# Unread matmuls around the output projection of a state-space chunk

## The edit

A matmul of the identity with the second half of `x0`, whose result nothing reads, is put at these places of TensorE's program: one ahead of each output projection but the last, after its wait for the gate branch `z`; two behind each; two at the end of each of the steps 0, 1 and 2 of the first chunk; and two at the end of each of the steps 5, 6, 7, 10 and 11 of the last chunk. That is 21 + 6 + 10 = 37 matmuls of 128 x 128 by 128 x 512 in float32. They write `bank[1]`, in the last chunk's steps `bank[0]`. They signal no semaphore.

```diff
--- before.py
+++ after.py
@@ -84,6 +84,8 @@
     ("u", "u", "u"), ("p",), (), (), ("p",), (), (), ("u", ("lost",), "u"))
 
 
+UNREAD_FIRST = {0: 2, 1: 2, 2: 2}
+UNREAD_LAST = {5: 2, 6: 2, 7: 2, 10: 2, 11: 2}
 EARLY_PE = {3: "mean", 6: "var", 9: "spread", 12: "logits"}
 EARLY_POOL = {7: "power"}
 EARLY_ACT = {5: "square", 8: "weights0", 10: "weights1", 12: "tokens", 14: "exp"}
@@ -1183,7 +1185,7 @@
                     s.cc[i % CC_RING], 16)
 
 
-def mamba_tensor(pe, m, s, k, bank, y_ps, c_ps, rest_of_norm, scaled, early):
+def mamba_tensor(pe, m, s, k, still, bank, y_ps, c_ps, rest_of_norm, scaled, early):
 
     def project(kk, piece, h=None, part=None):
 
@@ -1244,7 +1246,15 @@
                 mm = pe.matmul(bank[i], m.wdt[:, i * P:(i + 1) * P], m.dtr[:], start=True, stop=True)
             mm.then_inc(s.d_ps, 1)
 
+    def unread(ps, times):
+
+        for _ in range(times):
+            pe.matmul(ps, k.ident[:], still, start=True, stop=True)
+
     def out_proj(kk):
+        if kk < LAST:
+            pe.wait_ge(s.z, min(kk + 2, LAST + 1))
+            unread(bank[1], 1)
         pe.wait_ge(s.wo, 16 * (kk // CHUNKS) + 16)
         pe.wait_ge(s.z, min(kk + 2, LAST + 1))
         pe.wait_ge(s.gate, kk + 1)
@@ -1312,10 +1322,16 @@
                 elif item[0] == "out":
                     if kk:
                         out_proj(kk - 1)
+                        unread(bank[1], 2)
                 elif kk < LAST:
                     project(kk + 1, *item)
+            if kk == 0 and n in UNREAD_FIRST:
+                pe.wait_ge(s.z, 1)
+                unread(bank[1], UNREAD_FIRST[n])
             if kk == LAST and n in EARLY_PE:
                 early[EARLY_PE[n]]()
+            if kk == LAST and n in UNREAD_LAST:
+                unread(bank[0], UNREAD_LAST[n])
     for items in PE_ORDER:
         for item in items:
             if isinstance(item, int) and item < 0:
@@ -1917,7 +1933,7 @@
                         "spread": lambda: ln_spread(pe, l, k, ln, EARLY, c),
                         "logits": early_logits}
 
-            last_output = mamba_tensor(pe, m, s, k, bank, y_ps, c_ps, rest_of_norm,
+            last_output = mamba_tensor(pe, m, s, k, x0[:, T:SEQ], bank, y_ps, c_ps, rest_of_norm,
                                        lambda: pe.wait_ge(l.out, norm_done(0, CHUNKS - 1)), early_norm(0))
 
             pe.wait_ge(s.pd, len(DVE_STEPS))
```

## What the kernel has to compute

```python
for i in range(nl):                      # 4 layers
    h = _rms(x, norm_w[i])
    xi, z = jnp.split(einsum(h, W_in[i]), 2)         # 2 x 256 channels
    xc = _silu(conv_b[i] + causal convolution of xi with 4 taps)
    delta, Bm, Cm = jnp.split(einsum(xc, W_x[i]), [64, 80])
    delta = softplus(einsum(delta, W_dt[i]) + b_dt[i])
    deltaA = jnp.exp(delta[..., None] * A)           # 16 states
    BX = (delta * xc)[..., None] * Bm[:, :, None, :]
    hs = associative_scan(combine, (deltaA, BX), axis=1)
    y = jnp.einsum('bldn,bln->bld', hs, Cm) + D[i] * xc
    x = x + jnp.einsum('bld,ed->ble', y * _silu(z), W_out[i])
```

## Where the time went without the edit

| | |
|---|---|
| times, three runs | 714.63, 725.0, 766.16 us; median 725.0 |
| profiled execution | 718.18 us; span of the slowest core 716.4 us |
| spans of the 8 cores | 696.2 to 716.4 us |
| granted clock of the cores, mean | 0.933 to 0.968 |
| TensorE matmul busy | 644.3 us (90%), 2008 records |
| VectorE busy | 594.4 us (83%) |
| ScalarE busy | 440.0 us (61%) |
| GpSimd busy | 564.7 us (79%) |
| DMA | 55.49 MB, 77 GB/s |

### One profiled run, no edit

One profiled execution on the slowest core, in us unless ns is written; L12 is line 12 of the kernel. 1 busy time (PEld: TensorE's weight loads), 2 busy tenths in 40 slices (PEclk: granted clock), 3 DMA queues, 4 the chain that ended last, 5 costly groups with the idle time before them and its releaser, 6 DMA issues. The chain is left out here.

```text
span 716.4 us, 6802 instructions; the slowest of 8 cores (696.2 to 716.4 us)
## 1 busy us (share of the span) xinstructions
PE 644.3 (90%) x2008; PEld 345.5 (48%) x2008; DVE 594.4 (83%) x651; ACT 440.0 (61%) x715; POOL 564.7 (79%) x253
## 2 busy tenths in 40 slices
PE   7559989998998898998998999689899999999998
PEld 3224334334333333433433433234577777678877
DVE  2279999998999999999999999998577785583245
ACT  1555855764685585695585686552587776263186
POOL 2079899998989999999999999984588898431066
PEclk9959998997999999999999999979899999975599
DMA  6175665446277452558451554420110100000000
GB/s 171 36 153 83 132 134 89 97 83 123 81 108 161 99 102 47 147 116 138 84 147 33 140 98 111 105 59 9 67 43 29 61 0 1 1 0 1 0 1 8
DMA packets 30408, 55.49 MB, mean 77 GB/s; under 512 B 4748, under 2 KB 6156, under 8 KB 30372
## 3 DMA queue, kind: packets, MB, share of 16 engines
q1 hardware_dynamic: 29508, 53.80, 36.2%
q10 hardware_dynamic: 864, 1.26, 0.6%
HBM read 54.39 MB, written 0.66 MB: 77 GB/s over the span
## 5 line engine op out<-in xcount | busy, mean ns | idle before, releaser
L1650 POOL TENSOR_TENSOR m_bx<-m_u,m_bb 128x1024 f32<-128x1024 f32 (+1 forms) x104 | 295.3, 2863 | 24.0 <-DVE m_u L1511 22.1
L1402 ACT ACTIVATE m_a_ps<-m_delta,m_aneg 128x512 f32<-128x512 f32 x256 | 172.4, 684 | 107.2 <-DVE m_h L1539 105.1
L1276 PE MATMUL m_y_ps<-m_pd,ident 128*128 128x512 f32 x352 | 178.8, 637 | 15.4 <-ACT m_y_ps L1414 15.4
L1539 DVE TENSOR_TENSOR_SCAN m_h<-m_a_ps,m_carry,m_bx 128x512 f32<-128x512 f32 x128 | 155.4, 1262 | 0.0
L1539 DVE TENSOR_TENSOR_SCAN m_h<-m_a_ps,m_bx 128x512 f32<-128x512 f32 x128 | 148.0, 1204 | 0.7 <-ACT m_a_ps L1402 0.7
L550 POOL TENSOR_TENSOR f_gl<-f_g,f_gh 128x1024 fp32r<-128x1024 f32 (+1 forms) x48 | 103.7, 2175 | 32.9 <-ACT f_gh L528 32.3
L1276 PEld LDWEIGHTS m_y_ps<-m_pd,ident 128*128 128x128 f32 x352 | 66.5, 198 | 99.1 <-issue 76.9
L1550 DVE TENSOR_TENSOR m_pd<-m_h,m_c_ps 128x1024 f32<-128x1024 f32 x88 | 105.9, 1204 | 2.4 <-DVE m_h L1539 1.8
L1660 POOL TENSOR_TENSOR m_pq<-m_h,m_cc 128x1024 f32<-128x1024 f32 x40 | 94.1, 2358 | 0.8 <-DVE m_h L1539 0.8
L1276 PE MATMUL m_y_ps<-m_pq,ident 128*128 128x512 f32 x160 | 79.6, 621 | 2.1 <-POOL m_pq L1660 2.1
L523 ACT ACTIVATE f_g<-f_h_ps,f_bias 128x512 f32<-128x512 f32 (+1 forms) x96 | 54.2, 610 | 35.7 <-PE f_h_ps L414 34.2
(11 more groups left out here) (225 smaller groups left out, 939.8 us busy)
## 6 DMA issues: line engine op xcount, KB each, us to landing
m_bb<-rows SPq DMA_DIRECT2D x128, 256.0 KB, 6.2
m_cc<-rows SPq DMA_DIRECT2D x40, 256.0 KB, 7.7
f_w<-in_ew SPq DMA_DIRECT2D x8, 512.0 KB, 4.3
m_cw<-in_cw SPq DMA_DIRECT2D x3, 512.0 KB, 8.3
m_wp<-in_wp SPq DMA_DIRECT2D x3, 386.5 KB, 7.2
a_w<-in_aw SPq DMA_DIRECT2D x1, 538.0 KB, 5.6
x<-in_x SPq DMA_DIRECT2D x2, 256.0 KB, 5.8
m_cw<-in_cw ACTq DMA_DIRECT2D x1, 512.0 KB, 8.4
```

Of the source, the lines that this page charges most:

```text
L1276: mm = pe.matmul(y_ps[:, h, :], k.ident[:], p[:, h, :], start=False, stop=(at == STATES), skip_group_check=True)
L1402: act.activation(a_ps[:, i % A_BANKS, :], m.delta[:, kk % CHUNKS, h, :], ACT.Exp, scale=m.aneg[:, h * STATES + n:h * STATES + n + 1]).then ...
L1539: dve.tensor_tensor_scan(m.h[:, g % H_RING, h, :], a_ps[:, (HALVES * g + h) % A_BANKS, :], m.bx[:, g % BX_RING, h, :], 0.0 if first else m ...
L1650: pool.tensor_tensor(m.bx[:, slot:slot + w], u, bb, ALU.mult).then_inc(s.bx, 1)
```

## Expected

VectorE was taken to bound the kernel where the change acts, with TensorE late after gaps at chunk boundaries. The sum 718.2 - 5.5 (boundaries) - 2 (first chunk) gave about 711 us; the forecast was 712, range 702 to 724 us.

## On the chip

Change in run time: -0.48%.

The kernel with the change takes 716.1 us (median of 20 runs), the kernel before 718.98 us (median of 20). The ratio is 0.9952, with a 95% interval of 0.9928 to 0.9975: faster by about 3.5 us by the ratio (2.9 us between the two medians), where the prediction's sum took 7.5 us off the profiled time. The first three runs of before, with their median of 725.0 us, had lain high: over 20 runs it is 6 us lower.

What follows compares the result with a forecast made beforehand.

Steps and rivals of the forecast that it cites:

- The clock falls because TensorE idles at the boundary, and filling those 2.7 us holds it: Around a chunk's output projection: TensorE's clock is low after idling 0.84 and 1.88 us; unread matmuls there would hold 1.00.
- The unread matmuls are nearly free there: Around the output projection: one ahead and two behind take 3.0 us in 2.72 us of idle time; VectorE has the path.
- About 5.5 us back at the boundaries: At three chunk boundaries: core 3 gets back 3.5 + 1.6 + 0.4 us if the clock holds at 1.00.
- 2 us more from the first chunk: First chunk, clock 0.73 in 40 to 60 us: its six unread matmuls may give 2 us more.
- Nothing to at most 1 us in the last chunk: Last chunk, 440 to 480 us: ten matmuls give nothing to at most 1 us, and could cost as much.
- What happens after 620 us is a matter of how the stretches fall: After 500 us nothing changes directly; cores 3 and 6 stay last through a low clock after 620 us, left to chance.
- The time of 712 us: Whole kernel: 712 us forecast, from a sum of about 711 us, range 702 to 724 us.
- The chance of 0.36 for a gain of over 2%: Whole kernel: faster by over 2% was given 0.36, within 2% 0.59, slower by over 2% 0.05.

## Looking back

### Why the prediction was right in its main mechanism and twice too large

The main cause of the outcome: the 21 unread matmuls around the output projections keep TensorE's granted clock at 1.00 where a chunk begins, so that VectorE, which bounds the state space, no longer waits there. From its first to its last scan it took 449.3 us in the mean of the eight cores before and 445.2 us after. With those 21 matmuls alone it took 445.4 us, with the other 16, of the first and the last chunk, alone 448.6 us. In the four kernels with the 21 matmuls none of 32 profiled cores had a low clock between 100 and 440 us; in the four without them 25 of 32 had, and the other seven, with no low clock, took 444.3 to 445.4 us for the scans. The time of those 21 alone, 717.29 us, does not stand clear of the noise (ratio 0.9982, interval to 1.0009); with two idle gaps of the attention filled as well it is 704.49 us, against 708.67 us with these gaps filled and no change. With the whole change the slowest core became 3.5 us faster (ratio 0.9952), and the mean span over all cores went down by as much, from 707.0 us (12 runs) to 703.5 us (13 runs).

**The clock falls because TensorE idles at the boundary, and filling those 2.7 us holds it: right.** Before, four records of a product took 3.12 and 3.78 us behind the gaps and VectorE waited up to 3.0 us for the spreading of the norm's factors; after, the records take 1.98 us, that wait is gone, and no core has a clock below 1.00 in any stretch from 60 to 500 us. The gaps alone do not fix where it falls: before, core 1 stood for the same 0.84 and 1.88 us, its records behind them took 1.98 us, and its clock was 1.00 at every boundary up to 440 us. The section "HAM oscillation — how this bites in real kernels" of "TensorE: Matmul & The Clock Gate" in the Trainium skill tells of a kernel in which a wait that comes back in each tile makes the clock fall each time anew. The trace before agrees in part: core 3 had 0.83, 0.74 and 0.91 in the stretches of three boundaries, and 1.00 in those that begin at 220, 340 and 400 us.

**The unread matmuls are nearly free there: right.** The three at a boundary fill 0.84 us wholly and 1.88 us down to 0.16 us. On undisturbed cores the chunks behind the first two boundaries take 57.1 and 55.5 us with them and without them.

**About 5.5 us back at the boundaries: right for the core it was read from, too much for the kernel.** This is the first step that failed. Core 3 had lost 1.7, 3.7 and 0.5 us in the chunks behind three boundaries, 5.9 us in all, and needed 451.2 us for its scans. But it was one of the four worst of eight: core 1 had 445.4 us and nothing to win at a boundary. In the mean of the eight cores the boundaries gave back 3.8 us and the last chunk 0.3 us, 4.1 us in all. And the core that ends last after the change is another one. It reached its first scan 4 us later than core 3 had before (48.3 against 44.3 us), so of 6.4 us won in the scans and 0.9 us behind them 3.2 us were left between the two profiled spans.

**2 us more from the first chunk: wrong.** This is the second step that failed: the term measured 0.0 us. The low clock between 40 and 60 us (0.73 on core 3) was not on VectorE's path: the first chunk takes 54.3 us from its first scan to the next chunk's, on all 64 profiled cores, with its six unread matmuls or without them. Nor do they help what follows: with only the 16 matmuls of the first and the last chunk, all eight cores still lost time at the boundaries (scans of 447.2 to 450.8 us), where the clock fell to as little as 0.74.

**Nothing to at most 1 us in the last chunk: right.** Between 460 and 480 us VectorE is busy 20.00 of 20 us at a clock of 0.83 and of 1.00. Between 480 and 490 us it gets 9.69 us in place of 9.13 us done, 0.6 us, on the cores whose clock is low there. The last chunk took 53.3 us on six of the eight cores before and 52.2 us on two, and takes 52.7 us on all eight with the ten matmuls: 0.6 us won on the six, 0.5 us lost on the two, which the prediction had allowed for.

**What happens after 620 us is a matter of how the stretches fall: right, and larger than any term of the sum.** The rest of the kernel behind the last scan takes 204 to 208 us on most cores and 220 to 221 us on those whose clock falls to 0.50 about 3 us behind a gap of 1.03 us in the attention; two cores before, three after. Core 2 after the change has the same gap and keeps its clock until 649.6 us. The section "What's actually happening" of the same page of the Trainium skill says that the hardware which watches TensorE's activity does not start afresh with the kernel, so that its changes come at another place from run to run; two cores with the same gap, one at 0.50 and one at 1.00 behind it, are in keeping with that. The gain is not hidden by these falls but stands on top of them. With two idle gaps of the attention (0.68 and 1.03 us) filled by six unread matmuls, none of 32 profiled cores had the early fall, where 16 of 32 had it with the gaps open, and only a later one of 7 to 17 us stayed on each. So filled, the kernel without the change took 708.67 us and with it 705.16 us, again 3.5 us apart.

**The time of 712 us.** The sum began at the profiled 718.2 us, which 20 runs confirm (718.98 us), and took off 7.5 us where 3.5 us were to be had. That 716.1 us lies in the range of 702 to 724 us says little, as the kernel without the change (718.98 us) lies in it too. The chance of 0.36 for a gain of over 2% was too high. The only median known then, 725.0 us of three runs, was 6 us above that of 20 runs; against it, 712 us would have been a gain of 1.8%, where 0.48% was measured.

### What to carry to other kernels

When a low clock costs time on some cores and not on others, the sum has to be made for each core: a repair brings every core up to the one that had lost nothing, and the slowest core gains only what it had lost itself. Unread matmuls pay where the engine that bounds the stage waits for TensorE behind the gap (here 3.0 us for one spread), and bring nothing where it is busy anyway, even at a low clock (20.00 of 20 us at 0.83 in the last chunk). A chunk timed on each core from its first scan to the next chunk's shows which it is. Look for the gap that is worth most before filling any: the one in front of a stage that TensorE bounds cost 12 to 17 us on each core where the early fall followed it. Six unread matmuls, two in a gap of 0.68 us shortly ahead and four in that one, gained 1.35%, nearly three times the 0.48% of the 37 in the state space; what each of the two gaps gave was not measured.

### What was not expected of the hardware

The 16 matmuls of the first and the last chunk, alone, made the kernel slower by 0.67%, and not by their own time: in the profiled execution all eight cores had the early fall to a clock of 0.50 in the attention, some 150 us behind the last of these matmuls, where two of eight had it before. An estimate from the spans says the same of seven executions together: 44 of 56 cores took over 707.5 us, against 45 of 96 before. With the gaps there filled the loss was gone (ratio 0.983). Why more of them fell is open; the gap in front of the fall is 1.02 to 1.03 us on all eight, as in the other kernels. So here the effect of a few matmuls in one stage showed up as a clock in another, and a ratio within 1% was understood only together with each core's clock.

The moment of the first scan, which the start-up loads and norms precede, varied from 41.9 to 50.9 us between the profiled cores of these kernels, more than the whole change is worth.
